# Attention 3 beside both mixtures: the token halves half a mixture apart, in a hybrid of convolution, attention and experts

## The chip, the cores and the metric

One Trainium2 chip, all 8 cores, one image of the batch of 8 on each, without traffic between cores. The metric is the device time in microseconds (us) of the slowest core.

## What is computed

Each core holds one image of 64 channels by 256 pixels. Six residual blocks follow each other:

```
x = x + conv(groupnorm(x))            # rank-8 masked 1x1 convolution
x = x + attention1(groupnorm(x))      # over the 256 pixels
t = tokens of x                       # 256 tokens of 64 channels
t = t + attention2(layernorm(t))      # 8 heads, 4 key heads, rotary, causal
t = t + mixture1(layernorm(t))        # 8 experts, 64 -> 256 -> 64, GELU, top 2
t = t + attention3(layernorm(t))      # one head of 64, causal
t = t + mixture2(layernorm(t))        # as mixture 1, with a norm per expert; router on the un-normed block input
```

The change concerns the last three blocks. Both mixtures compute all 8 experts for all tokens, weigh them with gates (softmax of the two largest logits, zero elsewhere) and sum. Attention 3 is causal, so tokens 0 to 127 (half 0) need no key of half 1: a half 0 can be taken through attention 3 and on into mixture 2 before half 1 has left mixture 1. Half 1 needs the normed tokens of both halves.

## The kernel before, in words

All in float32, in one program with one instruction list for each engine, written out by hand. Every dependence is a semaphore; every engine works its list strictly in order, so the order of the lists is the schedule. `Chain` (a helper) gives VectorE's own steps a shared semaphore: `step` counts an instruction, `done` waits for all counted ones.

The 256 tokens are two halves `h` of 128, which lie on the partitions. The 8 experts are four pairs `p`. PSUM has eight banks, given out by hand: constants such as `X_BANK`, `SUM_BANK` and `S3_BANK` (lines 420 to 423) say which bank a step of each half writes.

The steps of a mixture `l` (0 or 1) for a half:
- `ln_moments` (line 279, VectorE: three small steps), `ln_root` (298, GpSimd: a power -0.5), `ln_scale` (306, VectorE), `ln_turn` (316, TensorE transposes) and `ln_turned` (321, VectorE copies it out): the norm, transposed.
- `mix_logits` (428, TensorE), `mix_top` (459, VectorE: largest logits, gap, indices), `gap_exp` (477, GpSimd), `mix_gate` (481, VectorE) and `mix_gates` (494, TensorE spreads the gates over the partitions), `mix_gates_out` (506, ScalarE copies them).
- for each pair: `mix_hidden` (433, TensorE, eight matmuls), `mix_gelu` (452, ScalarE), `mix_outputs` (514, TensorE, eight matmuls), `mix_product` (531, VectorE, times the gate), `mix_fold` (540, TensorE, adds the pair into `SUM_BANK`).
- `mix_residual` (550, VectorE) adds the sum to the tokens.

Hidden products alternate between two pairs of banks, and each waits until the GELU has freed its pair.

The steps of attention 3 for a half: the norm as above, then query and value (lines 902 and 904, TensorE; the key projection is folded into the query's), `third_query` (1049, VectorE), `single_scores` (334, TensorE: mask and scores), `single_largest` (347, VectorE), `single_exp` (352, ScalarE), `single_turn` (362, TensorE), `single_turned` (368, VectorE), `single_values` (379, TensorE), `single_residual` (392, VectorE). ScalarE needs one table for Exp and another for GELU; a small activation of a tile `warm` fetches the table ahead of its use.

`keep_warm` (line 246) issues matmuls of zeros into a bank that is free, as many as the table `WARM` names for that place. They compute nothing.

The order before: in a mixture, TensorE starts half 1's hidden products while half 0's outputs and folds are under way. Attention 3 of half 0 begins within the last output products of mixture 1. Then come attention 3 of half 1, alone but for matmuls of zeros, and mixture 2 with half 0 and half 1. Its first two hidden products lie around half 1's last attention products, and its first output product waits for attention 3 to be done, as their banks overlap.

Of the kernel before, what the change touches and what calls it, by code (L numbers as in the profile page):

```python
# [74 lines left out]
class Chain:  # L75
# [17 lines left out]
def build(nc, a, out):  # L93
    with ExitStack() as ctx:
# [34 lines left out]
        warm = sb("warm", [128, 2])  # L129
# [106 lines left out]
        n.xn, n.xT_ps = ([sem(f"ln_{name}{i}") for i in range(NORMS)] for name in ("xn", "xT_ps"))  # L236
        n.xT = [list(sems(f"ln_xT{i}_", "0 1")) for i in range(NORMS)]
# [41 lines left out]
        def ln_moments(dve, ch, i, h):  # L279

            ch.step(dve.bn_stats(st[:, i, h, :], T[i][:, h, :]))
            ch.done()
            ch.step(dve.bn_aggr(mv[:, i, h, :], st[:, i, h, :]))
            ch.done()
# [5 lines left out]
        def once_over_twice(dve, ch, h):  # L290

            ch.step(dve.tensor_scalar(lvar[:, 3, h, 1:2], mv[:, 3, h, 1:2], LN_EPS, None, ALU.add))
            ch.done()
            ch.step(dve.reciprocal(once_inv[:, h:h + 1], lvar[:, 3, h, 1:2]))
            ch.done()
            dve.tensor_tensor(once_over[:, h:h + 1], lvar[:, 3, h, 0:1], once_inv[:, h:h + 1], ALU.mult).then_inc(n.over, 1)

        def ln_root(gp, i, h):
            gp.wait_ge(n.var, HALF * i + h + 1)
            gp.tensor_tensor(lrstd[:, i, h:h + 1], lvar[:, i, h, 0:1], nhalf[:, 0:1], ALU.pow).then_inc(n.rstd, 1)  # L300
# [5 lines left out]
        def ln_scale(dve, i, h):  # L306

            used = C - 1 if i in NORM else C
            dve.wait_ge(n.rstd, HALF * i + h + 1)
# [23 lines left out]

        def single_scores(pe, w, g, h, at, causal):
# [4 lines left out]
            else:  # L339
                pe.wait_ge((m[0].hid, m[0].t)[h], (HALF * EP, HALF)[h])  # L340
                pe.matmul(bank(at)[:, PX * h:PX * h + PX], ident16[:, :], mask_mn[:, :], start=True, stop=False, skip_group_check=True)
                pe.wait_ge(g.q, h + 1)
            keys = PX * (h + 1) if causal else HW
            pe.matmul(bank(at)[:, 0:keys], w.q[half_rows(h), :], w.k[half_rows(h), 0:keys],  # L344
                      start=not causal, stop=True, skip_group_check=causal).then_inc(g.s_ps, 1)

        def single_largest(dve, w, g, h, at, causal):
            keys = PX * (h + 1) if causal else HW
            dve.wait_ge(g.s_ps, h + 1)
            dve.tensor_reduce(w.nmx[:, h:h + 1], bank(at)[:, 0:keys], AX.X, ALU.max, negate=True).then_inc(g.nmx, 1)  # L350
# [77 lines left out]
        def mix_logits(pe, l, h):  # L428

            pe.wait_ge(n.xT[NORM[l]][h], 1)  # L430
            pe.matmul(bank(X_BANK[h])[:, 0:E], xT[NORM[l]][0:C, PX * h:PX * h + PX], wg[:, l, :], start=True, stop=True).then_inc(m[l].lg, 1)

        def mix_hidden(pe, l, h, p):

            k = (EP + 1) * h + p
            if k in (2, 3):
# [22 lines left out]
        def mix_top(dve, ch, l, h):  # L459

            w = mix[l]
            dve.wait_ge(m[l].lg, h + 1)
            logit = bank(X_BANK[h])[:, 0:E]
            if l == 1:
                dve.wait_ge(n.ratio, h + 1)
                ch.step(dve.scalar_tensor_tensor(out=w.logit[:, h, :], in0=logit, scalar=once_ratio[:, h:h + 1], in1=part("prep", "bg3"),
                                                 op0=ALU.mult, op1=ALU.add))
                ch.done()
                logit = w.logit[:, h, :]
            ch.step(dve.max(w.top[:, h, :], logit))  # L470
            ch.done()
            dve.tensor_tensor(w.gap[:, h:h + 1], w.top[:, h, 1:2], w.top[:, h, 0:1], ALU.subtract).then_inc(m[l].gap, 1)  # L472
            dve.max_index(w.idx[:, h, :], w.top[:, h, :], logit).then_inc(m[l].top, 1)
            dve.wait_ge(m[l].top, h + 1)
            dve.tensor_copy(w.idxf[:, h, :], w.idx[:, h, 0:2]).then_inc(m[l].idx, 1)
# [5 lines left out]
        def mix_gate(dve, ch, l, h):  # L481

# [3 lines left out]
            ch.step(dve.tensor_scalar(w.second[:, h, :], iota8, w.idxf[:, h, 1:2], w.ex[:, h:h + 1], ALU.is_equal, ALU.mult))  # L486
            ch.done()
            dve.scalar_tensor_tensor(out=w.gate[:, h, :], in0=iota8, scalar=w.idxf[:, h, 0:1], in1=w.second[:, h, :],  # L488
                                     op0=ALU.is_equal, op1=ALU.add).then_inc(m[l].gate, 1)
            ch.step(dve.tensor_scalar(w.den[:, h:h + 1], w.ex[:, h:h + 1], 1.0, None, ALU.add))  # L490
            ch.done()
            ch.step(dve.reciprocal(w.g1[:, h:h + 1], w.den[:, h:h + 1]))
# [47 lines left out]
        def mix_fold(pe, l, h, p):  # L540

            pe.wait_ge(m[l].prod, EP * h + max(p, 1) + 1)
            if p == 0 and h == 1:
                pe.wait_ge(m[l].t, 1)
            last = pe.matmul(bank(SUM_BANK)[:, 0:C], mix[l].tmp[:, h, p, :], part("late", "fold"),  # L545
# [4 lines left out]
        def mix_residual(dve, ch, l, h, before, after):  # L550
            dve.wait_ge(m[l].out_ps, h + 1)
            ch.done()
            dve.scalar_tensor_tensor(out=after[:, h, :], in0=bank(SUM_BANK)[:, 0:C], scalar=mix[l].g1[:, h:h + 1], in1=before[:, h, :],
# [5 lines left out]
        def par_px(x):  # L559
# [4 lines left out]
        WARM = {"start": 10, "image": 4, "second_image": 5, "second_norm": 6, "first_rows": 3, "first_probabilities": 3, "first_turned": 1, "second_input": 2,  # L564
                "second_rows": 2, "first_maxima": 4, "second_maxima": 1, "first_sums": 3, "mixture_input": 1, "mixture_rows": 1, "projection": 2, "third_scores": 2,
                "third_probabilities": 3, "third_values": 2, "third_turned": 4, "third_last": 4}
# [30 lines left out]
        def _(gp):  # L597
# [55 lines left out]
            ln_root(gp, 1, 1)  # L653
            gap_exp(gp, 0, 1)
            for h in range(HALF):
                ln_root(gp, 2, h)
            ln_root(gp, 3, 0)
            once_root(gp, 0)
# [6 lines left out]
        def _(pe):  # L665
# [199 lines left out]
            ln_turn(pe, 1, 0, X_BANK)  # L865
            keep_warm(pe, 5, WARM["mixture_rows"])
            mix_hidden(pe, 0, 0, 0)
            keep_warm(pe, 5, WARM["projection"])
            projected(1)
            mix_hidden(pe, 0, 0, 1)  # L870
            mix_logits(pe, 0, 0)
# [5 lines left out]
            ln_turn(pe, 1, 1, X_BANK)  # L877
            mix_outputs(pe, 0, 0, 2)
            mix_gates(pe, 0, 0)
            mix_hidden(pe, 0, 1, 0)  # L880
            mix_logits(pe, 0, 1)
            mix_outputs(pe, 0, 0, 3)
            mix_hidden(pe, 0, 1, 1)
            mix_fold(pe, 0, 0, 0)
            mix_fold(pe, 0, 0, 1)
            mix_hidden(pe, 0, 1, 2)
            mix_outputs(pe, 0, 1, 0)
            mix_fold(pe, 0, 0, 2)
# [7 lines left out]
            def third_turn(h):  # L896
                ln_turn(pe, 2, h, X3_BANK)

            def third_projected(h):
                pe.wait_ge(n.xT[2][h], 1)  # L900
                pe.wait_ge((m[0].hid, m[0].gb)[h], (2 * EP - 1, HALF)[h])
                pe.matmul(bank(Q3_BANK[h])[half_rows(h), 0:PX], wqk3[half_rows(h), :], x[half_rows(h), PX * h:PX * h + PX],
                          start=True, stop=True).then_inc(g3.q_ps, 1)
                pe.matmul(bank(X3_BANK[h])[:, PX:PX + C], x[half_rows(h), PX * h:PX * h + PX], part("late", "wv3")[half_rows(h), :],
                          start=True, stop=True).then_inc(g3.v_ps, 1)

            mix_outputs(pe, 0, 1, 2)
            third_turn(0)
            mix_outputs(pe, 0, 1, 3)
            third_projected(0)  # L910
            mix_fold(pe, 0, 1, 0)
            mix_fold(pe, 0, 1, 1)
            single_scores(pe, a3, g3, 0, S3_BANK[0], True)
            mix_fold(pe, 0, 1, 2)
            mix_fold(pe, 0, 1, 3)
            keep_warm(pe, 2, WARM["third_scores"])
            single_turn(pe, a3, g3, 0, PT3_BANK[0], True)
            keep_warm(pe, 2, WARM["third_probabilities"])
            single_values(pe, a3, g3, 0, third_out(0), True)
            keep_warm(pe, 0, WARM["third_values"])  # L920
            third_turn(1)
            keep_warm(pe, 0, WARM["third_turned"])
            third_projected(1)
            single_scores(pe, a3, g3, 1, S3_BANK[1], True)
            keep_warm(pe, 0, WARM["third_last"])

            ln_turn(pe, 3, 0, X_BANK)
            single_turn(pe, a3, g3, 1, PT3_BANK[1], True)
            mix_hidden(pe, 1, 0, 0)
            single_values(pe, a3, g3, 1, third_out(1), True)  # L930
            mix_hidden(pe, 1, 0, 1)
            mix_logits(pe, 1, 0)
            pe.wait_ge(ld.w2_3, 16)
            mix_hidden(pe, 1, 0, 2)
            mix_outputs(pe, 1, 0, 0)
# [406 lines left out]
```

## Time and profile before

| what | us |
|---|---|
| median of 3 runs | 83.33 (82.49 to 83.9) |
| the profiled execution, its own time | 83.94 |
| its span on the slowest core, 7 | 81.2 |
| TensorE matmuls busy, core 7 | 71.9 (89%) |
| VectorE busy | 41.4 (51%) |
| ScalarE busy | 30.6 (38%) |
| GpSimd busy | 15.4 (19%) |

The span is from the first to the last instruction of a core; the time is taken on the device around it. Times in the rows are from the start of a core's span, and cores start their work at slightly different points of it. PE is TensorE, DVE VectorE, ACT ScalarE, POOL GpSimd. L448 is line 448 of the kernel. In a row of a window stand its ends and length, the busy us and count of PE, PEld (weight loads), DVE, ACT and POOL, the granted clock, the DMA share and GB/s. The granted clock is 1.00 at 2.4 GHz and 0.50 at 1.2 GHz.

### The profile page before, as it was taken

The page shows a single profiled execution, that of the slowest core. Times are in us where ns is not written, and L with a number is a line of the kernel's source. Part 1 is how long each engine was busy: PE and PEld are TensorE (multiplying, and loading weights), DVE is VectorE, ACT ScalarE, POOL GpSimd, SP SyncE. Part 2 cuts the span into 40 slices and gives each one's busy share as a digit, 9 for nine tenths or more (in the row PEclk, how much of TensorE's full clock was granted, in tenths as well). Part 3 has the DMA queues.
Part 4 walks back from the last instruction along what each step waited for, and adds up shares of the span by engine and source line. Part 5 has one row for each costly group of instructions (what it writes and reads, how often), then busy time and mean ns, then how long its engine had stood idle before and what let it go on. Part 6 is the DMA issues. An engine that isn't in the chain of part 4 may idle for free.

```text
span 80.7 us, 1829 instructions; the slowest of 8 cores (79.3 to 81.2 us)
## 1 busy us (share of the span) xinstructions
PE 72.2 (89%) x708; PEld 45.7 (57%) x708; DVE 41.2 (51%) x165; ACT 30.6 (38%) x67; POOL 16.2 (20%) x47
## 2 busy tenths in 40 slices
PE   3995998999999995989998999989999999989960
PEld 1321453656255363556586978857453876867940
DVE  0016765364747788264656093464664557391060
ACT  4300005462336335493252442492015762523500
POOL 7507408403500000002022020200220243020000
PEclk9999999999999999999999999999999999999999
DMA  1899998201850000000000000000000000000000
GB/s 15 157 302 251 280 178 179 57 4 20 292 219 4 0 0 0 0 12 0 0 8 0 0 0 0 8 0 0 0 0 0 0 0 8 0 4 0 16 0 16
DMA packets 2104, 4.10 MB, mean 51 GB/s; under 512 B 656, under 2 KB 1200, under 8 KB 1968
## 3 DMA queue, kind: packets, MB, share of 16 engines
q1 hardware_dynamic: 1952, 3.86, 18.5%
q10 hardware_dynamic: 144, 0.13, 0.9%
q8 instruction: 5, 0.08, 0.4%
q14 instruction: 3, 0.02, 0.1%
HBM read 3.91 MB, written 0.07 MB: 49 GB/s over the span
## 4 chain that ended last, share of the span: by engine, by line
PE 58%; DVE 23%; DMA 6%; issue 5%; POOL 4%; ACT 1%; DVEq 0%
PE PS L250 8%; PE PS L526 7%; PE PS L448 7%; DMA Xg<-in_x_dram 6%; PE PS L545 6%; PE PS L502 5%; PE PS L824 3%; DVE b_top L1142 3%; PE PS L410 3%; PE PS L319 2%; PE PS L344 2%; PE PS L675 2%; PE PS L384 2%; DVE m_tmp L537 2%; PE PS L754 2%
## 5 line engine op out<-in xcount | busy, mean ns | idle before, releaser
L250 PE MATMUL PS<-zeros 128*128 128x512 bf16 x58 | 18.0, 434 | 1.3 <-POOL zeros L599 1.3
L456 ACT ACTIVATE m_hid<-PS 128x512 f32<-128x512 f32 x16 | 9.5, 596 | 11.2 <-PE PS L448 11.0
L448 PE MATMUL PS<-ln_xT,w 64*128 64x128 f32 x128 | 11.3, 297 | 0.2 <-DVE ln_xT L326 0.2
L250 PEld LDWEIGHTS PS<-zeros 128*128 128x128 bf16 x58 | 5.7, 112 | 8.6 <-issue 4.5
L526 PE MATMUL PS<-m_hid,w 128*64 128x128 f32 x128 | 10.2, 283 | 0.0
L300 POOL TENSOR_TENSOR ln_rstd<-ln_var,nhalf 128x1 f32<-128x1 f32 x8 | 4.4, 552 | 28.7 <-DVE ln_var L286 26.9
L448 PEld LDWEIGHTS PS<-ln_xT,w 64*128 64x128 f32 x128 | 8.6, 186 | 2.2 <-issue 1.0
L526 PEld LDWEIGHTS PS<-m_hid,w 128*64 128x64 f32 x128 | 6.8, 136 | 1.4
L545 PE MATMUL PS<-pack_late,m_tmp 128*128 128x64 f32 x32 | 5.1, 286 | 1.2 <-DVE m_tmp L537 1.1
L537 DVE SCALAR_TENSOR_TENSOR m_tmp<-PS,pack_prep,m_gb 128x128 f32<-128x128 f32 x16 | 4.8, 342 | 2.5 <-ACT m_gb L509 2.5
L545 PEld LDWEIGHTS PS<-pack_late,m_tmp 128*128 128x128 f32 x32 | 4.1, 190 | 2.4 <-DVE m_tmp L537 2.0
L479 POOL TENSOR_TENSOR m_ex<-euler,m_gap 128x1 f32<-128x1 f32 x4 | 2.2, 548 | 12.2 <-DVE m_gap L472 12.2
L509 ACT ACTIVATE m_gb<-PS 128x512 f32<-128x512 f32 x4 | 2.4, 599 | 5.8 <-PE PS L502 5.8
L310 DVE TENSOR_SCALAR ln_x<-T,ln_mv,ln_rstd 128x128 f32<-128x128 f32 (+1 forms) x8 | 2.8, 345 | 3.1 <-POOL ln_rstd L300 3.1
L502 PE MATMUL PS<-pack_gn,m_gate 128*64 128x128 f32 x64 | 4.2, 274 | 0.0
L1016 ACT ACTIVATE b_P<-PS,score_scale 128x1024 f32<-128x1024 f32 x3 | 3.2, 1111 | 2.4 <-PE PS L817 1.3
L1142 DVE TENSOR_REDUCE b_top<-PS 128x8 f32<-128x1024 f32 (+1 forms) x2 | 3.5, 1758 | 0.8 <-PE PS L787 0.5
L502 PEld LDWEIGHTS PS<-pack_gn,m_gate 128*64 128x64 f32 x64 | 3.6, 137 | 0.3 <-DVE m_gate L488 0.3
L417 ACT ACTIVATE w<-PS 128x512 f32<-128x512 f32 x4 | 2.4, 592 | 3.4 <-PE PS L404 2.3
L1060 DVE BATCH_NORM_STATS2 stats<-Xg 128x6 f32<-128x512 f32 x1 | 0.7, 694 | 5.7 <-DMA Xg<-in_x_dram 5.7
L966 ACT ACTIVATE wvo<-PS 128x64 f32<-128x64 f32 x1 | 0.2, 224 | 8.5 <-PE PS L684 8.5
L326 DVE COPY ln_xT<-PS 128x128 f32<-128x128 f32 x7 | 2.0, 288 | 2.6 <-PE PS L319 2.6
(196 smaller groups left out, 109.6 us busy)
## 6 DMA issues: line engine op xcount, KB each, us to landing
w1raw<-in_w_dram SPq DMA_DIRECT2D x2, 512.0 KB, 10.1
w<-in_w_dram SPq DMA_DIRECT2D x2, 512.0 KB, 5.9
pack_mask<-in_mask_dram SPq DMA_DIRECT2D x2, 256.0 KB, 5.8
Xg<-in_x_dram SPq DMA_DIRECT2D x1, 320.0 KB, 4.9
pack_attn<-in_attn_dram SPq DMA_DIRECT2D x1, 290.0 KB, 6.1
pack_attn<-in_attn_dram SPq DMA_DIRECT2D x1, 176.0 KB, 7.4
pack_late<-in_late_dram SPq DMA_DIRECT2D x1, 160.0 KB, 7.9
pack_conv<-in_conv_dram ACTq DMA_DIRECT2D x1, 130.0 KB, 5.1
```

The lines of the kernel that those rows point to most:

```text
L250: pe.matmul(bank(at), zeros[:, 0:128], zeros[:, :], start=True, stop=True, skip_group_check=True)
L300: gp.tensor_tensor(lrstd[:, i, h:h + 1], lvar[:, i, h, 0:1], nhalf[:, 0:1], ALU.pow).then_inc(n.rstd, 1)
L310: dve.tensor_scalar(xn[i][:, h, :, 0:used], twice(T[i][:, h, 0:used]), mv[:, i, h, 0:1], lrstd[:, i, h:h + 1], ALU.subtract, ALU.mult).the ...
L410: last = pe.matmul(at[C * r:C * r + C, HID * p:HID * p + HID], center3[:, e, :], raw[1][:, e, :], start=True, stop=True, skip_group_check= ...
L448: last = pe.matmul(bank(HID_BANK[k % 2] + r)[:, PX * c:PX * c + PX], w1[l][half_rows(r), p, 128 * c:128 * c + 128], xT[NORM[l]][half_rows( ...
L456: act.activation(mix[l].hid[:, h, p, :, :, :].rearrange("p r c x -> p r (c x)"), PS[:, at:at + 2, 0:CH * PX], ACT.Gelu)\
L502: last = pe.matmul(bank(HID_BANK[k % 2])[half_rows(r), PX * p:PX * p + PX], expert, ident, start=True, stop=True, skip_group_check=True)
L526: last = pe.matmul(y_at(h, p)[C * r:C * r + C, :], w2[l][:, e, c, :], mix[l].hid[:, h, p, r, c, :], start=(c == 0), stop=(c == CH - 1), sk ...
L537: dve.scalar_tensor_tensor(out=w.tmp[:, h, p, :], in0=y_at(h, p), scalar=bias, in1=w.gb[:, h, p, :], op0=ALU.add, op1=ALU.mult).then_inc(m ...
L545: last = pe.matmul(bank(SUM_BANK)[:, 0:C], mix[l].tmp[:, h, p, :], part("late", "fold"), start=(p == 0), stop=(p == EP - 1), skip_group_ch ...
L1016: act.activation(P2[:, u, :, :, :].rearrange("p g r x -> p g (r x)"), PS[:, at:at + NKV, cols], ACT.Exp, scale=score_scale[:, 0:1])\
L1142: ch.step(dve.tensor_reduce(top2[:, h, :, :].rearrange("p r g -> p g r"), scores, AX.X, ALU.max))
```

## The change

- Attention 3 of half 0 is put into the second half of mixture 1 (after its hidden products), attention 3 of half 1 into the first half of mixture 2. TensorE's, VectorE's and ScalarE's lists from mixture 1 on are new in order.
- ScalarE switches tables twice more: Exp for half 0, GELU, Exp for half 1, GELU. Half 1's gates of mixture 1 are copied out after half 0's exponential, half 0's gates of mixture 2 after half 1's.
- The four folds of a half stand together (in mixture 2 those of half 0 stand behind half 1's gates), and each half has its own `SUM_BANK`.
- The banks of attention 3 and of the logits are new. Scores and query of a half share a bank, in other columns (`scores_of`).
- `mix_top`, `mix_gate`, `ln_moments` and `once_over_twice` are cut into single steps that return their count, and `done(upto)` waits for that count alone, so VectorE's list can interleave two such groups.
- `keep_warm` places and counts are new (`WARM`).
- GpSimd: the root of the third norm's half 0 ahead of half 1's gap, the fourth norm's half 0 ahead of the third's half 1; `nth_norm` counts them.

The diff, without the helpers that are only cut into steps:

```diff
-    def done(self):
-        self.eng.wait_ge(self.sem, self.n)
+    def done(self, upto=None):
+        self.eng.wait_ge(self.sem, self.n if upto is None else upto)
...
+        def scores_of(at, causal, keys):
+            return bank(at)[:, HW:HW + keys] if causal else bank(at)[:, 0:keys]
...
-        X_BANK, Y_BANK, SUM_BANK, PROJ_BANK = (6, 4), ((5, 7), (4, 7)), 5, (6, 4)
-        X3_BANK, Q3_BANK, S3_BANK, PT3_BANK, OUT3_BANK = (6, 4), (3, 2), (0, 7), (1, 4), (3, 5)
+        X_BANK, LOGIT_BANK, Y_BANK, SUM_BANK, PROJ_BANK = ((6, 4), (5, 6)), ((6, 7), (7, 6)), ((5, 7), (4, 7)), (5, 4), (6, 4)
+        X3_BANK, Q3_BANK, S3_BANK, PT3_BANK, OUT3_BANK = (6, 4), (5, 6), (5, 6), (5, 6), (6, 4)
...
         def mix_hidden(pe, l, h, p):
             k = (EP + 1) * h + p
-            if k in (2, 3):
+            if l == 1 and k == 0:
+                pe.wait_ge(m[0].hid, HALF * EP)
+            elif l == 1 and k == 1:
+                pe.wait_ge(m[0].gb, HALF)
+            elif k in (2, 3):
...
         def mix_outputs(pe, l, h, p):
             pe.wait_ge(m[l].hid, EP * h + p + 1)
-            if h == 1 and p == 0:
-                pe.wait_ge(m[l].idx, HALF)
             if h == 1 and p == 2:
                 pe.wait_ge(m[l].prod, EP)
-            if l == 1 and h == 0 and p == 0:
-                pe.wait_ge(g3.t, HALF)
+            if (l, h, p) in ((0, 1, 2), (1, 0, 2)):
+                pe.wait_ge(m[l].idx, h + 1)
...
-"mixture_rows": 1, "projection": 2, "third_scores": 2, "third_probabilities": 3, "third_values": 2, "third_turned": 4, "third_last": 4}
+"mixture_rows": 1, "projection": 1, "third_query": 1, "third_probabilities": 1, "third_values": 2, "third_products": 2,
+"third_scores": 2, "third_turned": 1}
```

TensorE's new list, from the first hidden product of mixture 1 on:

```
mix_hidden(0,0,0); mix_logits(0,0); mix_hidden(0,0,1); keep_warm 1; projected(1)
mix_hidden(0,0,2); mix_outputs(0,0,0); mix_hidden(0,0,3); mix_outputs(0,0,1)
mix_gates(0,0); ln_turn(1,1); mix_outputs(0,0,2); mix_outputs(0,0,3)
mix_hidden(0,1,0); mix_fold(0,0,0..3); mix_hidden(0,1,1); mix_logits(0,1)
mix_hidden(0,1,2); mix_hidden(0,1,3); mix_outputs(0,1,0)
ln_turn(2,0); mix_outputs(0,1,1); third_query(0); third_value(0)
keep_warm 1; single_scores(0); mix_gates(0,1); keep_warm 1; single_turn(0)
keep_warm 2; single_values(0); mix_outputs(0,1,2); mix_outputs(0,1,3); keep_warm 2
mix_fold(0,1,0); mix_fold(0,1,1); ln_turn(3,0); mix_fold(0,1,2); mix_fold(0,1,3)
mix_hidden(1,0,0..2); ln_turn(2,1); mix_hidden(1,0,3)
third_query(1); third_value(1); mix_logits(1,0); single_scores(1); mix_outputs(1,0,0)
keep_warm 2; single_turn(1); mix_outputs(1,0,1); keep_warm 1; single_values(1)
mix_gates(1,0); mix_outputs(1,0,2); mix_outputs(1,0,3)
ln_turn(3,1); mix_hidden(1,1,0); mix_logits(1,1); mix_hidden(1,1,1); mix_hidden(1,1,2)
mix_outputs(1,1,0); mix_hidden(1,1,3); mix_outputs(1,1,1); mix_gates(1,1)
mix_outputs(1,1,2); mix_fold(1,0,0); mix_outputs(1,1,3); mix_fold(1,0,1..3); mix_fold(1,1,0..3)
```

ScalarE's new list, from the same point:

```diff
+            for p in range(EP):
+                mix_gelu(act, 0, 0, p)
+            mix_gates_out(act, 0, 0)
+            for p in range(EP):
+                mix_gelu(act, 0, 1, p)
+            act.activation(warm[:, 3:4], warm[:, 0:1], ACT.Exp)
+            third_value(0)
+            single_exp(act, a3, g3, 0, S3_BANK[0], True)
+            mix_gates_out(act, 0, 1)
+            act.activation(warm[:, 4:5], warm[:, 0:1], ACT.Gelu)
+            for p in range(EP):
+                mix_gelu(act, 1, 0, p)
+            third_value(1)
+            act.activation(warm[:, 5:6], warm[:, 0:1], ACT.Exp)
+            single_exp(act, a3, g3, 1, S3_BANK[1], True)
+            act.activation(warm[:, 6:7], warm[:, 0:1], ACT.Gelu)
+            mix_gates_out(act, 1, 0)
+            for p in range(EP):
+                mix_gelu(act, 1, 1, p)
+            mix_gates_out(act, 1, 1)
```

VectorE's new list in mixture 1 and attention 3 of half 0 (each name is one or a few small instructions; mixture 2 follows the same pattern):

```
top, index(0,0); residual of attention 2 (1); gap(0,0); ln_stats(1,1); cast(0,0); ln_aggregate(1,1)
second_gate(0,0); ln_variance(1,1); both_gates(0,0); ln_scale(1,1); gate_sum(0,0); ln_turned(1,1)
mix_product(0,0,0..3); gate_inverse(0,0); mix_residual(0,0); ln_moments(2,0)
top, index(0,1); ln_scale(2,0); gap, cast(0,1); ln_turned(2,0); second_gate, gate_sum(0,1)
third_query(0); both_gates(0,1); single_largest(0); gate_inverse(0,1); third_inverse(0)
single_turned(0); mix_product(0,1,0); third_residual(0); moments(3,0)
mix_product(0,1,1); mix_product(0,1,2); ln_scale(3,0); mix_product(0,1,3); ln_turned(3,0)
mix_residual(0,1); ln_moments(2,1); ln_scale(2,1); ln_turned(2,1); once_over_twice(0); third_query(1)
```

## Rows read from the trace of the kernel before

**Rows 1.** The cores: span and mean granted TensorE clock.
```profile
core 5: 80.7 us, clock 1.000
...
core 7: 81.2 us, clock 0.979
```

**Rows 2.** The page of core 7, part 4: the chain's shares by engine.
```profile
PE 58%; DVE 21%; DMA 8%; issue 4%; POOL 3%; SPq 1%; ACT 1%; DVEq 0%
```

**Rows 3.** Chain of core 5 from 38 on: start, length (us), what.
```profile
38.55 0.71 PE PS L448 x8
...
45.41 0.65 PE PS L448 x8
...
47.52 0.66 PE PS L545 x4
...
50.64 0.59 PE PS L526 x8
51.23 0.87 PE PS L502 x16
...
52.54 0.26 PE PS L319
...
53.39 0.37 PE PS L902 x2
...
57.83 0.43 PE PS L250 x2
...
60.13 0.16 PE PS L341
60.30 0.63 PE PS L344 x2
...
63.26 0.64 PE PS L384 x4
...
77.38 1.12 PE PS L545 x8
...
78.52 0.28 DVE T L553
```

**Rows 4.** Groups of instructions, core 5, 38.5 to 78.9.
```profile
L250 PE MATMUL PS<-zeros 128*128 128x512 bf16 x17 | 4.7, 380 | 0.0
```

**Rows 5.** Timeline of core 5: start, length, engine, line, operation, operands.
```profile
50.03 0.28 DVE L553 SCALAR_TENSOR_TENSOR T<-PS,m_g,T 128x64 f32<-128x64 f32 x1 [1.32 <-PE PS L545]
...
51.06 0.55 POOL L300 TENSOR_TENSOR ln_rstd<-ln_var,nhalf 128x1 f32<-128x1 f32 x1 [3.86 <-DVE ln_var L286]
...
52.84 0.29 DVE L326 COPY ln_xT<-PS 128x128 f32<-128x128 f32 x1 [0.84 <-PE PS L319]
...
61.42 0.47 ACT L355 ACTIVATE a_P<-PS,a_nmx 128x256 f32<-128x256 f32 x1 [1.02 <-DVE a_nmx L350]
...
62.00 1.28 ACT L1031 ACT_TABLE_LOAD   x1
...
62.04 0.29 DVE L326 COPY ln_xT<-PS 128x128 f32<-128x128 f32 x1 [0.65 <-PE PS L319]
62.04 0.44 PE L365 MATMUL PS<-pack_gn,a_P 128*128 128x128 f32 x2
...
63.30 0.20 ACT L1031 ACTIVATE warm<-warm 128x1 f32<-128x1 f32 x1
```

**Rows 6.** Core 7: ends of its stretch in the chain, and two windows.
```profile
37.91 0.71 PE PS L448 x8
...
79.00 0.28 DVE T L553
...
55.00:56.00 1.00, 1.00 (x6) 0.73 (x6) 0.50 (x3) 0.46 (x2) 0.00 (x0) 0.57 0.00 0
...
58.00:59.00 1.00, 1.00 (x6) 0.60 (x6) 0.28 (x1) 0.00 (x0) 0.00 (x0) 0.72 0.00 0
```

**Rows 7.** Window 38.5 to 51.9 on core 0: busy time, count, clock, DMA.
```profile
38.50:51.90 13.40, 12.86 (x160) 10.29 (x161) 7.18 (x36) 5.37 (x9) 2.19 (x4) 1.00 0.00 1
```

More of the change, by code:

```diff
@@ L276, in bounds_pow2, with ln_stats, ln_aggregate, ln_variance @@
                 .then_inc(s.score_scale, 1)
[L279 to L284, printed above, removed]
+        def ln_stats(dve, ch, i, h):
+            return ch.step(dve.bn_stats(st[:, i, h, :], T[i][:, h, :]))
+        def ln_aggregate(dve, ch, i, h, stats):
+            ch.done(stats)
+            return ch.step(dve.bn_aggr(mv[:, i, h, :], st[:, i, h, :]))
+        def ln_variance(dve, ch, i, h, moments):
+            ch.done(moments)
             if i < 3:
@@ L354, in single_exp @@
             act.wait_ge(g.nmx, h + 1)
-            act.activation(w.P[:, h, 0:keys], bank(at)[:, 0:keys], ACT.Exp, bias=w.nmx[:, h:h + 1],
+            act.activation(w.P[:, h, 0:keys], scores_of(at, causal, keys), ACT.Exp, bias=w.nmx[:, h:h + 1],
                            accum_out=w.den[:, h:h + 1]).then_inc(g.p, 1)
@@ L542, in mix_fold @@
             pe.wait_ge(m[l].prod, EP * h + max(p, 1) + 1)
-            if p == 0 and h == 1:
-                pe.wait_ge(m[l].t, 1)
-            last = pe.matmul(bank(SUM_BANK)[:, 0:C], mix[l].tmp[:, h, p, :], part("late", "fold"),
+            last = pe.matmul(bank(SUM_BANK[h])[:, 0:C], mix[l].tmp[:, h, p, :], part("late", "fold"),
                              start=(p == 0), stop=(p == EP - 1), skip_group_check=True)
@@ L653, in _ @@
             ln_root(gp, 1, 1)
+            ln_root(gp, 2, 0)
             gap_exp(gp, 0, 1)
-            for h in range(HALF):
-                ln_root(gp, 2, h)
             ln_root(gp, 3, 0)
+            ln_root(gp, 2, 1)
             once_root(gp, 0)
@@ L927, in _ @@
-            ln_turn(pe, 3, 0, X_BANK)
-            single_turn(pe, a3, g3, 1, PT3_BANK[1], True)
-            mix_hidden(pe, 1, 0, 0)
-            single_values(pe, a3, g3, 1, third_out(1), True)
[L931 to L935, printed above, removed]
-            mix_hidden(pe, 1, 0, 3)
-            mix_outputs(pe, 1, 0, 1)
-            ln_turn(pe, 3, 1, X_BANK)
+            for p in range(3):
+                mix_hidden(pe, 1, 0, p)
@@ L954, in _ @@
             mix_outputs(pe, 1, 1, 2)
+            mix_fold(pe, 1, 0, 0)
             mix_outputs(pe, 1, 1, 3)
+            for p in range(1, EP):
+                mix_fold(pe, 1, 0, p)
             for p in range(EP):
@@ L1181, in _ @@
+            top_cast(dve, 0, 0)
+            moments = ln_aggregate(dve, ch, 1, 1, stats)
+            second = second_gate(dve, ch, 0, 0)
+            ln_variance(dve, ch, 1, 1, moments)
+            both_gates(dve, ch, 0, 0, second)
             ln_scale(dve, 1, 1)
-            ln_turned(dve, 1, 1, X_BANK)
-            mix_top(dve, ch, 0, 1)
-            for p in range(2):
+            total = gate_sum(dve, ch, 0, 0)
+            ln_turned(dve, 1, 1, X_BANK[0])
+            for p in range(EP):
@@ L1185, in _ @@
                 mix_product(dve, 0, 0, p)
-            mix_gate(dve, ch, 0, 1)
-            for p in range(2, EP):
-                mix_product(dve, 0, 0, p)
-            second_mixture_done(dve, ch, 0)
+            first = gate_inverse(dve, ch, 0, 0, total)
+            mix_residual(dve, ch, 0, 0, first, T[1], T[2])
+            dve.wait_ge(m[0].t, 1)
+            ln_moments(dve, ch, 2, 0)
+            top = top_logits(dve, ch, 0, 1)
+            top_index(dve, ch, 0, 1, top)
             ln_scale(dve, 2, 0)
+            top_gap(dve, ch, 0, 1, top)
@@ new lines, in _ @@
+            total = gate_sum(dve, ch, 0, 1)
+            third_query(dve, 0)
+            both_gates(dve, ch, 0, 1, second)
+            single_largest(dve, a3, g3, 0, S3_BANK[0], True)
+            first = gate_inverse(dve, ch, 0, 1, total)
+            third = third_inverse(dve, ch, 0)
+            single_turned(dve, a3, g3, 0, PT3_BANK[0], True)
+            mix_product(dve, 0, 1, 0)
+            third_residual(dve, ch, 0, third)
+            dve.wait_ge(g3.t, 1)
+            stats = ln_stats(dve, ch, 3, 0)
@@ L1201, in _ @@
+            moments3 = ln_aggregate(dve, ch, 3, 0, stats)
+            ln_variance(dve, ch, 3, 0, moments3)
+            mix_product(dve, 0, 1, 1)
+            mix_product(dve, 0, 1, 2)
+            ln_scale(dve, 3, 0)
+            mix_product(dve, 0, 1, 3)
+            ln_turned(dve, 3, 0, X_BANK[1])
+            mix_residual(dve, ch, 0, 1, first, T[1], T[2])
+            dve.wait_ge(m[0].t, 2)
+            ln_moments(dve, ch, 2, 1)
             ln_scale(dve, 2, 1)
-            third_residual(dve, 0)
@@ L1219, in _ @@
-            ln_turned(dve, 3, 1, X_BANK)
-            mix_top(dve, ch, 1, 1)
-            for p in range(2):
-                mix_product(dve, 1, 0, p)
-            mix_gate(dve, ch, 1, 1)
-            for p in range(2, EP):
-                mix_product(dve, 1, 0, p)
-            mix_residual(dve, ch, 1, 0, T[3], T[4])
+            second = second_gate(dve, ch, 1, 0)
+            both_gates(dve, ch, 1, 0, second)
+            third_residual(dve, ch, 1, third)
+            dve.wait_ge(g3.t, 2)
+            stats = ln_stats(dve, ch, 3, 1)
@@ new lines, in _ @@
+            moments3 = ln_aggregate(dve, ch, 3, 1, stats)
+            ln_variance(dve, ch, 3, 1, moments3)
+            once = once_variance(dve, ch, 1, moments3)
+            total0 = gate_sum(dve, ch, 1, 0)
+            once = once_inverse(dve, ch, 1, once)
+            ln_scale(dve, 3, 1)
+            once_over_twice(dve, ch, 1, once)
+            ln_turned(dve, 3, 1, X_BANK[1])
+            mix_product(dve, 1, 0, 0)
+            mix_product(dve, 1, 0, 1)
+            scaled = scaled_logits(dve, ch, 1)
```

266 lines of the change are left out of this document (143 added, 123 removed).

## The prediction

> **What bounds the kernel now.** I read the cores first, then the chain of waits, the groups of instructions, and the pieces of the chain. Core 7 is the slowest, with a mean granted clock of 0.979; core 5 had the full one [rows 1]. The profiled execution took 83.94 us: the 81.2 of core 7 and 2.74 around them. The runs shown have a median of 83.33, 0.6 less. TensorE holds 58% of the chain that ended last, VectorE 21% [rows 2]. The change acts from mixture 1 on, so I take the stretch from its first hidden product to the last residual. On core 5, at full clock, that is 38.55 to 78.52, 39.97 us [rows 3]. TensorE is busy there nearly throughout, but not with work alone: 17 of its matmuls are zeros, 4.7 us of busy time [rows 4], run while attention 3 goes step by step over TensorE, VectorE and ScalarE. Two in a row hold the chain for 0.43 [rows 3], so 17 are 3.7 us. These and true waits are what the change can win.
>
> **TensorE's work after the change.** Lengths are those of core 5's chain [rows 3]: hidden product 0.65 (16 of them, 10.4 us), output product 0.59 (16, 9.44), gates 0.87 (4, 3.48), fold 0.28 by the eight matmuls in 1.12 (16, 4.48), turn of a normed half 0.26 (5, 1.3), logits by estimate half a turn (4, 0.52), query and value 0.37 each (4, 1.48). In attention 3 the mask is 0.16 and the scores 0.63 for 256 keys; for 128 I take two thirds, 0.42: 1.37 for both halves. Probabilities turned are 0.44 for two blocks [rows 5] and half that for one, 0.66. Values are 0.64 for two blocks and half for one, 0.96. The output projection, two matmuls like a query, is 0.37. That is 34.5 us of real work, the same before and after. The zeros go from 17 to 10 (one at the projection, nine in attention 3), 2.15: 36.6 in all.
>
> Are these lengths too long? From 45.41 to 53.76 TensorE ran four hidden products, five outputs, four folds, gates, turn, logits and a query, 8.29 by these lengths, in 8.35 us with a wait of about 0.2 ahead of the folds at 47.52 [rows 3]. So they are up to 1.6% long, 0 to 0.55 over the whole; I take 0.3.
>
> **The waits that are left.** I walked each engine's new order by hand from 38.55, with the lengths of rows 3 and 5.
> - *Mixture 1, half 0.* Half 1's moments no longer stand behind half 0's gap, index and gate sum but between them. TensorE goes without a wait from the projection to the gates (43.1) and half 1's turn (43.9), whose input is ready at 43.1. Its four folds now stand together, from 46.1, and the residual is at 47.3, where it was at 50.03 [rows 5]. The price is that half 1's later hidden products move back by some 1 us, which nobody waits for yet.
> - *The norm behind it.* Residual, moments, GpSimd root of 0.55, scaling and turn take from 50.03 to 52.84 now, and a copy of 0.29 follows [rows 5]. They now lie beside three hidden products, logits and an output (2.67): a wait below 0.4, and the next output product covers that.
> - *Attention 3, half 0.* Query, value and scores go out between 50.8 and 52.2. Half 1's gates (0.87) cover maximum and exponential, zeros the rest. Values end at 54.2. Output products 2 and 3 and two zeros cover residual, moments, root and scaling. The next turn is at 56.4 between the folds, and the first hidden product of mixture 2 at 57.3. Now it can't start before the copy of 62.04 ends [rows 5]: 5 us earlier, but half 1 of attention 3 is still to come.
> - *Mixture 2, half 0.* The third hidden product waits 0.05 to 0.1 for the first GELU. Half 1's turn is at 59.4, its query at 60.3, its scores end at 62.0, the maximum at 62.5 (by estimate as long as the exponential over the same keys). On ScalarE the GELUs end at 61.0, a short copy of the values follows, then a table load of 1.28 to 62.6 [rows 5] and the warm activation: bare by some 0.2. Behind it the exponential, 0.47 and its sum [rows 5]. An output product and two zeros cover most; TensorE waits 0.2 to 0.35.
> - *The last norm.* Values end at 65.1; residual, moments, root and scaling take until 67.1, beside gates and two output products (2.05). The turn at 67.2 has a bare copy behind it, a wait of 0.35 to 0.4: nothing is left to put there.
> - *The end.* 8.3 us of products, gates and eight folds, the folds of half 0 beside half 1's gate copy and products: no wait.
>
> These waits are 0.6 to 0.85, and I take 0.85. A handover costs 0.02 from the last fold to the last residual [rows 3]; for some five bare ones at twice that I add 0.2. The stretch is 36.6 - 0.3 + 1.05 = 37.35, against 39.97: **2.6 us less**, with ends at 2.3 and 3.3.
>
> What is added: two table loads with a warm activation each on ScalarE, 2.8 us, hidden but for the 0.2 (the whole 2.8 if ScalarE had no slack). The split VectorE functions issue the same instructions. GpSimd's root (2,0) goes ahead of the exponential of a gap: up to 0.55 for that gap's gates, covered in the walk. DMAs: the first store leaves about 1 us before the last, not 4, so at most its own issue could delay the last one. Nothing is late next but TensorE's own work.
>
> On core 5 the span goes from 80.7 to 78.1, and the profiled execution would be 80.8 with no clock lost. From the median it is 83.33 - 2.6 = **80.7 us**.
>
> **A rule weighed.** ScalarE's table load is 1.28, and its next activation starts 0.02 after it, at 63.30 [rows 5]. The Trainium skill, ScalarE: Activation LUTs, "What ACT_TABLE_LOAD costs", adds a drain of about 1380 ns to each switch of set. By the row the load is all there is; by the rule the walk comes out as in the first rival, some 1.7 us worse. The trace disagrees with it.
>
> **The rivals.**
> - *A switch costs twice its load.* Each exponential of attention 3 then comes up to 1.28 later; half 0 has a slack of 0.9, half 1 none: 0.4 + 1.3 = 1.7 comes back, 82.4 us. Against it: the 0.02 above. Chance 0.03.
> - *The handovers aren't covered.* At some ten places in the walk TensorE's fixed order meets another engine within 0.3 us. Late by 0.16 at each, it gives back 1.6: 82.3. For it: a late step now delays the mixture behind it, not zeros. Against it: the interleaved 8.35 us of today have one wait of 0.2. Chance 0.13.
> - *The clock falls once, in packed work.* Core 7 had a granted clock of 0.57 from 55 to 56, near 1.2 GHz for 2.4, until it rose within 58 to 59 [rows 6], all of it in attention 3's zeros, waits and short matmuls. Its stretch was 41.09 us, 37.91 to 79.00 [rows 6], 1.1 longer than core 5's, though zeros and waits took in much of it. In packed work such 3.4 us would cost up to 1.7 on the core that sets the time: 82.4. For it: seven zeros fewer. Chance 0.08.
> - *Slower: the clock stays down.* The same fall from attention 3's half 0 on, into mixture 2: each us at 1.2 GHz costs up to 0.5 there. The gain is gone at 5.2 us of it, 2% slower (85.0) comes at 8.6, and with 10 us it is 85.7. For it: the work behind is packed, and a core that is behind has nothing to make it up with. Against it: no core here shows more than about 3.5 us below full clock at a time. Chance 0.05.
>
> All eight cores ran packed from 38.5 to 51.9 at 1.00; one of the eight rows stands here [rows 7]. The Trainium skill, TensorE: Matmul & The Clock Gate, "Seeing it yourself", has a limiter that takes the clock of a whole die down once three of its cores run dense matmuls. This trace doesn't bear it out; it would fall under the last rival.
>
> **How the numbers follow.** The forecast has 0.71. A measurement of this kernel tells about 2% from no change: faster is below 81.66, slower above 85.0. Faster is the forecast and the lighter half of the single fall: 0.75. Within 2% are the handovers, the table and the rest of the single fall: 0.20. Slower is 0.05. The range starts at 79.4, where 36.6 - 0.55 has no wait at all (3.9 less), and goes to 82.5, which takes in the three middle rivals.
>
> **What would show it.** In the changed profile: ten zeros matmuls in this stretch, six table loads, the first residual of mixture 1 some 9 us after its first hidden product (11.5 now), the first hidden product of mixture 2 at 18.8 (about 24 now), half 1's exponential right behind its load, and the stretch at 37.3 on a core at full clock. The prediction is wrong if TensorE waits for more than 2 us in the stretch, or if a core loses clock in packed work.

## The result, and the profile after

The changed kernel takes 79.63 us against 83.17 in the same measurement: a ratio of 0.958, 95% interval 0.949 to 0.968. That is faster, inside the range, and 1.1 us below the 80.7 that was forecast. Two executions are left out of all that follows, one of the changed kernel's four at 119.9 us and one of the kernel before at 101.2, each with a mean granted clock below 0.7 on some cores; the median of the changed kernel's other three is 79.51.

The stretch from the start of the first hidden product of mixture 1 to the start of the last residual repeats so closely that it is the better ruler. Before, it is 39.96 to 39.98 us on the six cores at full clock, and 41.09 and 41.10 on the two that lost some [rows 3, 6]. After, it is 37.06 or 37.07 on all eight. It can be read off the chain of waits, here of the slowest core, 2, as start, length and what; the lines answer to rows 3 and, for what lies between, to the walk in the prediction.

```profile
38.60 0.71 PE PS L469 x8
...
42.93 0.87 PE PS L540 x16
...
44.06 1.02 PE PS L562 x16
...
45.73 1.03 PE PS L579 x8
...
50.26 0.36 PE PS L931 x2
...
54.22 0.29 DVE T L411
...
57.03 0.73 PE PS L469 x8
...
60.81 0.22 ACT a_v L1065
...
61.05 1.28 ACT L1074
...
62.35 0.20 ACT warm L1074
62.55 0.46 ACT a_P L372 x2
...
63.06 0.44 PE PS L382 x2
...
66.92 0.34 PE PS L334
...
67.28 0.30 DVE ln_xT L341
...
67.72 0.73 PE PS L469 x8
...
75.66 0.28 DVE T L587
```

What to see: half 0's four folds (L579, 45.73) stand together. Attention 3 of half 0 runs from its query (L931, 50.26) to its residual (L411, 54.22). The first hidden product of mixture 2 (57.03) is 18.4 us after the first of mixture 1; before, the copy that it had to wait for ended 23.8 us after it [rows 3, 5]. From 60.81 to the turn at 63.06 the chain leaves TensorE: the value copy, the table load and half 1's exponential stand in it, though TensorE has work until it waits 0.28 us ahead of the turn. The copy of the last norm (67.28) is bare too. From there on the view of waits shows none of TensorE.

TensorE's share of the stretch, in the row of a window, before (core 5) and after (core 2), and its waits after:

```profile
38.55:78.52 39.97, 38.15 (x407) 28.29 (x407) 20.91 (x102) 16.18 (x30) 5.99 (x11) 1.00 0.01 2
```

```profile
38.60:75.66 37.06, 35.49 (x400) 27.48 (x400) 20.92 (x101) 19.14 (x34) 6.02 (x11) 1.00 0.01 2
```

```profile
58.44 0.71 PE L469 MATMUL PS<-ln_xT,w 64*128 64x128 f32 x8 [0.24 <-ACT m_hid L477]
...
63.06 0.44 PE L382 MATMUL PS<-pack_gn,a_P 128*128 128x128 f32 x2 [0.28 <-ACT a_P L372]
...
66.92 0.33 PE L334 MATMUL PS<-pack_gn,ln_x 128*128 128x128 f32 x1 [0.23 <-DVE ln_x L325]
67.72 0.71 PE L469 MATMUL PS<-ln_xT,w 64*128 64x128 f32 x8 [0.48 <-DVE ln_xT L341]
```

The matmuls are the same but for the seven zeros (407 and 400). By these rows, in which the ends of matmuls are modelled, TensorE is busy for 2.66 us less and idle for 0.25 us less.

The cores, and the zeros matmuls of the stretch on core 2; before there were 17 and the lowest clock was 0.979 [rows 1, 4]:

```profile
core 2: 77.8 us, clock 0.998
...
core 5: 76.8 us, clock 1.000
```

```profile
L252 PE MATMUL PS<-zeros 128*128 128x512 bf16 x10 | 3.3, 385 | 0.0
```

**How 3.5 us come from 2.9.** The stretch gives 2.91. The kernel before ran 43 more times beside the experiments below. In 23 of these executions no core's mean clock was below 0.985; their medians are 83.17 us for the whole time, 80.5 for the slowest core's span and 2.73 for the time outside it. The changed kernel's three executions have spans of 77.3 to 77.8, no core below 0.992, and 1.89 to 1.95 outside. So the span gives the 2.9 of the stretch, and the time outside it some 0.8 more. In the other 20 a core had lost clock, as cores 4 and 7 in the profiled execution, where the stretch is 1.1 longer. There the slowest span has a median of 81.2 but the time outside only 2.05, 83.51 in all: a lost clock added about 0.3 to the whole time, not 1.1. The time outside the span is in no row of a profile, and its cause stays open (below).

### The profile page after: what moved, and what is told of

It is laid out like the page before. It is cut to its first block, busy times and chain, and to the rows that moved or that the text cites. A ratio compares the mean times of both kernels' runs of the same rounds, so it can differ in the third digit from the quotient of the medians.

```text
span 77.8 us, 1819 instructions; the slowest of 8 cores (76.1 to 77.8 us)
## 1 busy us (share of the span) xinstructions
PE 69.1 (89%) x701; PEld 44.8 (58%) x701; DVE 41.1 (53%) x165; ACT 33.5 (43%) x71; POOL 16.0 (21%) x47
## 4 chain that ended last, share of the span: by engine, by line
PE 59%; DVE 18%; DMA 7%; ACT 5%; POOL 4%; issue 4%; DVEq 0%
PE PS L469 12%; PE PS L562 8%; DMA Xg<-in_x_dram 7%; PE PS L252 6%; PE PS L579 5%; PE PS L540 4%; PE PS L859 3%; DVE b_top L1182 3%; PE PS L427 3%; PE PS L334 2%; POOL ln_rstd L315 2%; PE PS L710 2%; PE PS L401 2%; ACT L1074 2%; PE PS L789 2%
## 5 line engine op out<-in xcount | busy, mean ns | idle before, releaser
L252 PE MATMUL PS<-zeros 128*128 128x512 bf16 x51 | 16.3, 431 | 1.4 <-POOL zeros L634 1.3
L252 PEld LDWEIGHTS PS<-zeros 128*128 128x128 bf16 x51 | 4.7, 107 | 8.4 <-issue 4.3
L579 PE MATMUL PS<-pack_late,m_tmp 128*128 128x64 f32 x32 | 4.5, 279 | 0.0
L579 PEld LDWEIGHTS PS<-pack_late,m_tmp 128*128 128x128 f32 x32 | 4.0, 193 | 0.8 <-DVE m_tmp L573 0.5
```

Of the source, the lines that this page charges most:

```text
L252: pe.matmul(bank(at), zeros[:, 0:128], zeros[:, :], start=True, stop=True, skip_group_check=True)
L579: last = pe.matmul(bank(SUM_BANK[h])[:, 0:C], mix[l].tmp[:, h, p, :], part("late", "fold"), start=(p == 0), stop=(p == EP - 1), skip_group ...
```

## The experiments

Two theories were set against each other. A: TensorE is packed, and its own work, zeros included, sets the time. B: where attention 3 runs, its chain over the other engines sets the time, and what stands beside it on TensorE is free until it is longer than the chain. All times are beside runs of the kernel before on the same chip; "stretch" is that of cores at full clock.

**Seventeen zeros again.**

```diff
-                "mixture_rows": 1, "projection": 1, "third_query": 1, "third_probabilities": 1, "third_values": 2, "third_products": 2,
-                "third_scores": 2, "third_turned": 1}
+                "mixture_rows": 1, "projection": 2, "third_query": 2, "third_probabilities": 2, "third_values": 3, "third_products": 4,
+                "third_scores": 2, "third_turned": 2}
```

> The changed kernel with 17 zeros matmuls in the stretch from the first hidden product of mixture 1 to the last residual, in place of 10. Theory A (TensorE is packed there, its own work sets the time): 7 x 0.22 = 1.5 us longer than the changed kernel (79.6), so about 81.1. Theory B (in attention 3's steps the handovers to VectorE and ScalarE set the time, and zeros only stand in waits): under 0.7 us longer.

Measured: 80.53 us, ratio 0.973 (0.961 to 0.985); stretch 37.98. Seven zeros more cost 0.92 of the 1.5 that they would as bare work. Neither theory has it all: some places had room for one more, others not.

**No zeros in attention 3.**

```diff
-                "mixture_rows": 1, "projection": 1, "third_query": 1, "third_probabilities": 1, "third_values": 2, "third_products": 2,
-                "third_scores": 2, "third_turned": 1}
+                "mixture_rows": 1, "projection": 1, "third_query": 0, "third_probabilities": 0, "third_values": 0, "third_products": 0,
+                "third_scores": 0, "third_turned": 0}
```

> The changed kernel without its nine zeros matmuls in attention 3 (the one at the projection stays). Theory A: 2.0 us shorter, 77.6. Theory B: the zeros stand where TensorE would wait anyway, so 0 to 0.5 us shorter at full clock; and if the clock falls on a core for want of them, up to 1.7 us longer.

Measured: 81.19 us, ratio 0.981 (0.966 to 0.996). Where the clock held, on six cores, the stretch is 36.83 to 36.85, only 0.22 shorter: theory B. On cores 3 and 4 it is 38.06. (Core 5 has a mean clock of 0.978 as well, but lost it from 8 to 13 us, ahead of the stretch.) The windows of core 3, and below them those of core 0, where the clock held (from, to, length, busy time and count of PE, PEld, DVE, ACT and POOL, granted clock, DMA share, GB/s):

```profile
61.00:62.00 1.00, 0.12 (x3) 0.01 (x1) 0.39 (x3) 0.97 (x5) 0.12 (x1) 1.00 0.00 0
62.00:63.00 1.00, 0.98 (x10) 0.68 (x10) 0.61 (x3) 1.00 (x1) 0.00 (x0) 0.82 0.00 0
63.00:64.00 1.00, 1.00 (x8) 0.82 (x4) 0.32 (x2) 0.38 (x2) 0.00 (x0) 0.50 0.00 0
64.00:65.00 1.00, 1.00 (x10) 0.88 (x11) 0.52 (x3) 0.00 (x0) 0.00 (x0) 0.50 0.00 0
65.00:66.00 1.00, 1.00 (x14) 1.00 (x11) 0.58 (x5) 0.00 (x0) 0.55 (x1) 0.50 0.06 16
```

```profile
61.00:62.00 1.00, 0.11 (x1) 0.14 (x2) 0.34 (x3) 0.97 (x5) 0.00 (x0) 1.00 0.00 0
62.00:63.00 1.00, 0.98 (x11) 0.60 (x12) 0.62 (x2) 1.00 (x1) 0.00 (x0) 1.00 0.00 0
```

On core 3 TensorE is busy for 0.12 of the microsecond in which half 1 waits for its exponential. Right behind it the clock is at 0.50, 1.2 GHz, and packed work meets it: 1.22 us lost. On every core TensorE waits 0.90 or 0.91 us ahead of the turn, and six keep their clock, core 0 among them. So the wait doesn't make a fall certain; what decides is not shown. All four executions of this kernel had at least one core at a mean clock of 0.978 or less. Of the 26 executions of the changed kernel and of its versions with seventeen zeros, the folds apart, VectorE's old order, two more loads at half 0 and the Exp table one GELU earlier, two had one below 0.985, and both times the trace has the fall ahead of the stretch, in the part that is common to all kernels here. So the nine zeros cost 0.22, and with them no fall was seen in this stretch.

**Ten zeros in the kernel before.**

```diff
-                "second_rows": 2, "first_maxima": 4, "second_maxima": 1, "first_sums": 3, "mixture_input": 1, "mixture_rows": 1, "projection": 2, "third_scores": 2,
-                "third_probabilities": 3, "third_values": 2, "third_turned": 4, "third_last": 4}
+                "second_rows": 2, "first_maxima": 4, "second_maxima": 1, "first_sums": 3, "mixture_input": 1, "mixture_rows": 1, "projection": 1, "third_scores": 1,
+                "third_probabilities": 2, "third_values": 1, "third_turned": 3, "third_last": 2}
```

> The kernel before with 10 zeros matmuls in that stretch in place of 17, nothing else changed. If fewer zeros alone give the gain, 1.5 us shorter (81.7). If the gain is the cover that the other half's mixture gives, and these zeros stood in waits, within 0.5 us of the kernel before, or longer by up to 1 us through the clock.

Measured: 82.3 us, ratio 0.993 (0.988 to 0.998), stretch 39.59. Of the 2.91 us, 0.38 is to be had by fewer zeros alone. The new order is worth the rest, 2.53 with ten zeros on either side, and 1.99 with seventeen (39.97 to 37.98). On cores 1 and 7 the stretch is 40.15, with the clock lost again.

**Half 0's folds apart.**

```diff
-            for p in range(EP):
-                mix_fold(pe, 0, 0, p)
             mix_hidden(pe, 0, 1, 1)
-            mix_logits(pe, 0, 1)
+            mix_fold(pe, 0, 0, 0)
+            mix_fold(pe, 0, 0, 1)
             mix_hidden(pe, 0, 1, 2)
+            mix_fold(pe, 0, 0, 2)
+            mix_fold(pe, 0, 0, 3)
+            mix_logits(pe, 0, 1)
             mix_hidden(pe, 0, 1, 3)
```

> The changed kernel with half 0's folds of mixture 1 put back between half 1's hidden products (folds 0, 1 behind the second, folds 2, 3 and the logits behind the third). TensorE's work is the same. The residual of half 0 comes 1.3 us later, by two hidden products. Theory A: no change (within 0.3). Theory B (half 0's path through norm and attention 3 is what TensorE meets next, with no slack): 0.7 to 1.3 us longer.

Measured: 80.37 us, ratio 0.970 (0.959 to 0.981), stretch 37.78: 0.72 longer with the same work on TensorE (half 1's logits move behind a hidden product with the folds). Its chain (core 2; half 0's residual at 46.99 stands in it, which it doesn't in the changed kernel):

```profile
46.37 0.60 PE PS L579 x4
...
46.99 0.29 DVE T L587
...
48.02 0.56 POOL ln_rstd L315
...
48.61 0.36 DVE ln_x L325
...
49.01 0.33 PE PS L334
```

The way from the residual over the norm to its turn (L334) is bare here. So putting the folds together, which costs and saves no work, is part of what moved half 0 forward, and worth 0.72 of the 2.91.

**VectorE's order in mixture 1 as before** (gap, index and cast in one go, then all of half 1's moments, then the gates):

```diff
+            top_gap(dve, ch, 0, 0, top)
             top_index(dve, ch, 0, 0, top)
-            added = second_residual(1)
...
+            top_cast(dve, 0, 0)
+            ch.done(second_residual(1))
+            ln_moments(dve, ch, 1, 1)
...
```

> The changed kernel with VectorE's list in mixture 1, half 0, as before the change: gap, index and cast of half 0 in one go, then residual and moments of half 1, then the gates. TensorE takes half 1's turn only 5.2 us into the stretch, behind the gates, and its input was ready 0.9 earlier, so by the walk nothing changes: 37.06 within 0.1. If the finer VectorE order carries part of the gain, 0.3 or more longer.

Measured: 79.57 us, ratio 0.957 (0.949 to 0.965); stretch 37.06 to 37.08. This edit is worth nothing: half 1's turn stands behind the gates in either order. Only this place was tried, not the interleaving in mixture 2.

**Half 1's attention 3 alone.** Half 0 stays within mixture 1, half 1 runs behind mixture 1 with 12 zeros, and mixture 2 follows. The other engines' lists are put in the same order, and there is one pair of table loads fewer. TensorE's list:

```diff
...
+            keep_warm(pe, 0, 4)
+            ln_turn(pe, 2, 1, X3_BANK)
+            keep_warm(pe, 0, 4)
+            third_query(1)
+            third_value(1)
+            single_scores(pe, a3, g3, 1, S3_BANK[1], True)
+            keep_warm(pe, 0, 4)
+            single_turn(pe, a3, g3, 1, PT3_BANK[1], True)
             for p in range(3):
                 mix_hidden(pe, 1, 0, p)
+                if p == 0:
+                    single_values(pe, a3, g3, 1, third_out(1), True)
...
```

> The changed kernel with attention 3 of half 1 taken out of mixture 2: it runs behind mixture 1 with 12 zeros matmuls around it, as in the kernel before, and mixture 2 starts behind its probabilities; one pair of table loads fewer. Half 0 stays as changed. If the cover that mixture 2 gives to half 1 is most of the gain, the stretch is back at 39.5 to 40.5. If each half's cover gives about half of 2.9, it is at 38.5.

Measured: 83.63 us, ratio 1.011 (1.002 to 1.019), stretch 40.81, above both guesses. TensorE waited 0.98 us for half 0's gates, which this version had put too early. So once more, with `mix_gates(pe, 1, 0)` behind `mix_outputs(pe, 1, 0, 3)`:

> The kernel with attention 3 of half 1 alone behind mixture 1, once more, with half 0's gates of mixture 2 behind its four output products. In the first version TensorE waited 0.98 us for those gates. If that wait was the experiment's own flaw, the stretch goes from 40.81 to 39.8 to 40.0, which is the kernel before (39.97): one half's cover alone is worth nothing. If it stays at 40.5 or more, the flaw was hidden by something else.

Measured: 83.41 us, ratio 0.996 (0.991 to 1.001), stretch 39.96 or 39.97 on six cores, as in the kernel before, and 41.2 on the two that lost clock. Its chain (core 0):

```profile
55.98 0.29 DVE T L587
...
57.01 0.56 POOL ln_rstd L315
...
57.60 0.36 DVE ln_x L325
...
58.00 0.33 PE PS L334
58.33 0.86 PE PS L252 x4
59.19 0.36 PE PS L931 x2
...
60.83 0.44 DVE a_nmx L367
...
61.29 0.57 ACT a_P L372 x2
...
61.91 0.44 PE PS L382 x2
```

Half 0's attention 3 is hidden, and nothing is won: half 1's norm, which the kernel before put beside half 0's attention 3, now has nothing beside it. In the kernel before the two halves covered each other in part. That the two stretches agree to 0.01 us should not be read as a law: this version has 19 zeros against 17, and four of them stand in its chain for 0.86 us (58.33), so fewer might win a few tenths. Here the gain came when both halves had a mixture beside them; half 1 covered and half 0 not was not tried.

**Two more table loads where ScalarE idles, and where it doesn't.**

```diff
             act.activation(warm[:, 4:5], warm[:, 0:1], ACT.Gelu)
+            act.activation(warm[:, 1:2], warm[:, 0:1], ACT.Exp)
+            act.activation(warm[:, 7:8], warm[:, 0:1], ACT.Gelu)
```

> The changed kernel with two more table loads (Exp, then GELU, with their warm activations, 2.8 us of ScalarE) between half 1's gates of mixture 1 and the first GELU of mixture 2. ScalarE idles there for 2.83 us, so my walk says: hidden, the stretch of 37.06 grows by 0 to 0.2. If a switch costs twice its row (the rival with the drain), ScalarE is 2.8 us more behind and the stretch grows by over 2.

```diff
             act.activation(warm[:, 5:6], warm[:, 0:1], ACT.Exp)
+            act.activation(warm[:, 1:2], warm[:, 0:1], ACT.Gelu)
+            act.activation(warm[:, 7:8], warm[:, 0:1], ACT.Exp)
```

> The changed kernel with the same two more table loads right ahead of half 1's exponential, where the walk says ScalarE has no slack. By the row (1.28 each and 0.11 for the warm activation): the exponential comes 2.7 to 2.8 us later, and the stretch grows by the same, 37.06 to 39.8. If TensorE's own work set the time there, it would grow by under 1.5.

Measured: half 0: 79.33 us, ratio 0.957 (0.949 to 0.965), stretch 37.13, 0.07 longer for 3.0 us of ScalarE. Half 1: 84.74 us, ratio 1.020 (1.010 to 1.031), stretch 41.30 at the least, 4.24 longer, where 2.8 was expected. ScalarE in the second, and TensorE's turn behind it, core 2:

```profile
60.19 1.28 ACT L1074 ACT_TABLE_LOAD   x1
...
61.69 1.28 ACT L1075 ACT_TABLE_LOAD   x1
...
63.19 1.28 ACT L1076 ACT_TABLE_LOAD   x1
64.49 0.20 ACT L1076 ACTIVATE warm<-warm 128x1 f32<-128x1 f32 x1
64.60 0.46 ACT L372 ACTIVATE a_P<-PS,a_nmx 128x256 f32<-128x256 f32 x1
...
65.20 0.44 PE L382 MATMUL PS<-pack_gn,a_P 128*128 128x128 f32 x2 [3.28 <-ACT a_P L372]
```

Its windows behind the gap:

```profile
65.00:66.00 1.00, 0.80 (x6) 0.64 (x8) 0.49 (x2) 0.98 (x3) 0.00 (x0) 0.77 0.00 0
66.00:67.00 1.00, 1.00 (x9) 0.60 (x6) 0.52 (x3) 0.65 (x2) 0.00 (x0) 0.50 0.00 0
```

A switch is 1.50 here, load to load (61.69 to 63.19): 1.28 and the warm activation. Two of them are 3.0, and the exponential comes 3.0 later against the stretch's start (26.86 us behind it, 23.85 in the changed kernel). So the 2.8 expected was a switch priced 0.1 too low. The rest, 1.24 us and more, is put down to the clock: it fell on all eight cores, for 1.2 to 1.3 us on four of them and 1.8 to 2.7 on the others (stretches up to 42.79).

**The Exp table one GELU earlier.**

```diff
-            for p in range(EP):
+            for p in range(EP - 1):
                 mix_gelu(act, 1, 0, p)
-            third_value(1)
             act.activation(warm[:, 5:6], warm[:, 0:1], ACT.Exp)
+            third_value(1)
             single_exp(act, a3, g3, 1, S3_BANK[1], True)
             act.activation(warm[:, 6:7], warm[:, 0:1], ACT.Gelu)
+            mix_gelu(act, 1, 0, EP - 1)
```

> The changed kernel with the Exp table of half 1 loaded one GELU earlier: the fourth GELU of half 0 in mixture 2 goes behind the exponential and the reload. The exponential (at 62.45 now) can start when the maximum is done, 62.11 to 62.15, and TensorE's turn behind it waits now: stretch 0.3 us shorter, 36.75. If TensorE is packed there, no change; if the late GELU holds the fourth output product, longer by up to 0.5.

Measured: 79.19 us, ratio 0.954 (0.949 to 0.960); stretch 36.77 or 36.78, 0.29 shorter. It beats both kernels in the stretch; against the changed one the whole times' intervals overlap. Its chain (core 1) goes from the scores (L361) over TensorE's own work to the turn:

```profile
60.14 0.63 PE PS L361 x2
60.76 0.59 PE PS L562 x8
61.35 0.54 PE PS L252 x2
61.89 0.43 PE PS L382 x2
```

**The kernel before, as a kernel of its own.**

> The kernel before once more, as a kernel of its own beside the runs it is compared with. If what lies outside the slowest span (1.9 us in every run of the changed kernels, 1.9 to 3.6 in the runs of before) belongs to the kernel, this copy shows 1.9 to 3.6 as well. If it belongs to the place of those runs in the measurement, this copy shows 1.9 in each run, and its median lies 0.5 us under theirs.

Measured: 84.13 us, ratio 1.016 (1.004 to 1.028) against itself (its other set has 83.55), with a core's clock lost in three of four executions; stretch 39.96 to 39.99. So whole times of one and the same program can differ by about 1% between two sets, and ratios as near to 1 as those of ten zeros or of half 1 alone have to rest on their stretches. Outside the slowest span lie 1.96 to 2.99 us, so it isn't the place in the measurement. Yet the kernel before with ten zeros, which differs in six numbers, has 1.85 to 1.98 in all ten executions. What in the program decides it stays open.

## Why the prediction was right, and where it was off

- *Bound and ruler.* The stretch repeats to 0.02 us, so it can be read against the sum. TensorE is busy for 35.49 of its 37.06 us, as forecast. But its matmuls are worth their own length only outside attention 3's steps: there nine fewer gave 0.22, while 3.0 us more of ScalarE lengthened the stretch by at least that.
- *The walk.* Against 38.55 as start in the walk and 38.60 here, it had the gates at 43.1 (42.93), the folds at 46.1 (45.73), half 0's query at 50.8 (50.26), mixture 2 at 57.3 (57.03), half 1's second turn at 67.2 (66.92). Less the 0.05 between the starts, it ran 0.2 to 0.6 late. The order and the places of the waits were right, the lengths of work too long: two output products in a row take 1.02 (44.06), not 1.18, and eight fold matmuls in a row 1.03, not 1.12. The correction of 0.3 was too small for that. Half 0's residual is at 46.81 (47.3 in the walk), 8.2 us behind the first hidden product, not some 9. There are ten zeros as said, and four table loads in the stretch, six in the whole program.
- *The sum.* 37.35 was 0.29 too long, within its 2.3 to 3.3 us of gain (2.91). That it came so near is partly luck: it had 36.3 of work and 1.05 of waits, where the rows show TensorE busy for 35.49 and idle for 1.57. Work 0.8 too long, waits 0.5 too short.
- *The zeros.* They were priced as work, seven fewer as 1.5 us. The experiments give 0.38 (before) and 0.92 (after) for seven. Most of that 1.5 belongs to the waits which the zeros filled. The split between waits and zeros was wrong.
- *Table loads.* Hidden at half 0, bare at half 1, as said. The bare part was put at 0.2, and taking it away gave 0.29. The rival with a second load's length is out: the load ends at 62.33 and the warm activation starts at 62.35, and two more switches in an idle place cost 0.07. The Trainium skill, ScalarE: Activation LUTs, "What ACT_TABLE_LOAD costs", has a drain of about 1380 ns on top; these rows have none.
- *Handovers.* The rival expected 1.6 us of late steps, and it did not come. TensorE's four waits of 0.2 and more in the stretch are 0.24, 0.28, 0.23 and 0.48, 1.23 in all. The walk had 0.05 to 0.1 for the first, 0.2 to 0.35 for the second, next to none for the third and 0.35 to 0.4 for the fourth: the places were right but for one, the sizes mostly too small.
- *Clock.* The falls in packed work that two rivals had did not come in the changed kernel's three executions, nor did the clock of a whole die go down. Falls did come in other kernels: they cost 1.22 us in the one without zeros, below the "up to 1.7", and up to 2.7 behind the 3.3 us gap that two more loads made.
- *The size.* The terms that were mis-sized lie outside the stretch. Of the 1.1 us between 80.7 and 79.63, 0.29 is the sum's, and 0.16 is the kernel before, which had 83.17 in this measurement and not 83.33. The other 0.6 comes from taking what lies around the spans, 2.74 us, as fixed: it was 1.9. A lost clock, of which the forecast took nothing off, adds about 0.3 where it comes. What brought the time around the spans down is not known, so the forecast's mechanism is right for the 2.9 us and silent on the rest.

## What to carry to other kernels

When two halves take turns, ask for each what lies beside its chain, after the change as well: hiding one of two chains gave nothing here (39.97 against 39.97), as the other lost its company. Price filler work by what it stands in, not by its own length. And if some work that needs the old table can wait until the exponential is done, load the new table ahead of that work: here 0.29 us for one GELU moved.

## What was not expected of the hardware

- TensorE's clock fell within attention 3 on two of eight cores around a microsecond with TensorE busy 0.12 (core 3), for 1.22 us of lost time, and held on the six others with the same wait of 0.9 us. It fell on all eight around a gap of some 3.3 us without a matmul, for 1.2 to 2.7 us. The Trainium skill, TensorE: Matmul & The Clock Gate, "What's actually happening", says that the default state is throttled and activity releases it; the return from 0.50 to 1.00 in packed work agrees with that.
- The time outside the slowest span is 1.85 to 2.0 us in nearly all executions of the other kernels here (2.3 at most, with half 1's attention 3 alone) and 1.85 to 3.6 in the one before. No row of a profile was found that tells why.
